# Sparse attention: value and output matrix applied ahead of the weighted sum, sum and add by tile, expert choice two steps behind

### Which function is being tuned?

```python
q = summaries @ Wq + bq
k = summaries @ Wk + bk
v = summaries @ Wv + bv
scores = jnp.einsum('bnd,bmd->bnm', q, k) / math.sqrt(d_)
scores = scores + causal
topk_vals, topk_idx = jax.lax.top_k(scores, K)               # K = 8
sparse = jnp.full_like(scores, -jnp.inf).at[bi, ri, topk_idx].set(topk_vals)
attn = jax.nn.softmax(sparse, axis=-1)
out = jnp.einsum('bnm,bmd->bnd', attn, v)
return out @ Wo + bo
...
logits = x_flat @ router_w.T + router_b
routed_idx = jnp.argmax(logits, axis=-1)
```

### What does the change do?

`weighted` and `projected` are replaced: `values` multiplies the transposed tokens `yT` by `WVO` in banks 0 and 1, ScalarE copies the products to `YV`, and `weighted`, now by tile, sums them in banks 6 and 7, only over the key tiles up to its own. Three of a batch's four tiles are summed in the batch's own step, the fourth at the start of the next. The reciprocal, the add and the statistics are done by tile. `Y` has two buffers instead of three. Expert choice trails by two steps instead of three.

```diff
-        Y, yT, qT = sb("Y", [P, 3, TB, E]), ...
+        Y, yT, qT = sb("Y", [P, 2, TB, E]), ...
-        pT, avT = sb("pT", [P, TB, S]), sb("avT", [P, EC, S])
+        pT, YV = sb("pT", [P, TB, S]), sb("YV", [P, 2, TB, E])
...
-            def weighted(b, d):
-                pe.wait_ge(p_copied, b * TB + TB)
-                pe.wait_ge(q_ready, min(b + 2, B) * EC)
-                for k in range(TB):
-                    last = nc.tensor.matmul(g.PS[:, d, k * P:S], Y[:, b % 3, k, d * P:(d + 1) * P], pT[:, k, k * P:S],
-                                            start=(k == 0), stop=(k == TB - 1))
-                last.then_inc(av_done, 1)
-
-            def projected(b):
-                pe.wait_ge(av_ready, b * EC + EC)
-                if b > 1:
+            def values(b):
+                pe.wait_ge(q_ready, b * EC + EC)
+                for t in range(TB):
+                    for d in range(EC):
+                        last = nc.tensor.matmul(g.PS[:, t // 2, t % 2 * E:(t % 2 + 1) * E], yT[:, b % 2, d, t * P:(t + 1) * P],
+                                                WVO[:, d], start=(d == 0), stop=(d == EC - 1), skip_group_check=True)
+                    if t % 2:
+                        last.then_inc(v_done, 1)
+
+            def weighted(b, t):
+                n = b * TB + t
+                pe.wait_ge(p_copied, n + 1)
+                pe.wait_ge(v_ready, b * EC + EC)
+                if t < 2 and b > 1:
                     pe.wait_ge(l_read, b - 1)
-                for t in range(TB):
-                    n = b * TB + t
-                    if n > 1:
-                        pe.wait_ge(added, n - 1)
-                    for d in range(EC):
-                        last = nc.tensor.matmul(g.PS[:, 6 + t % 2, 0:E], avT[:, d, t * P:(t + 1) * P], WVO[:, d],
-                                                start=(d == 0), stop=(d == EC - 1))
-                    last.then_inc(o_done, 1)
+                if n > 1:
+                    pe.wait_ge(added, n - 1)
+                for k in range(t + 1):
+                    last = nc.tensor.matmul(g.PS[:, 6 + t % 2, 0:E], pT[:, k, t * P:(t + 1) * P], YV[:, b % 2, k],
+                                            start=(k == 0), stop=(k == t))
+                last.then_inc(o_done, 1)
...
             queries(0)
+            values(0)
             scores(0, 0)
             scores(0, 1)
             for s in range(B):
                 if s > 0:
-                    weighted(s - 1, 0)
+                    weighted(s - 1, 3)
                 scores(s, 2)
-                if s > 0:
-                    weighted(s - 1, 1)
-                if s > 2:
-                    turn_routed(s - 3)
+                if s > 1:
+                    turn_routed(s - 2)
                 turn_probs(s, 0)
                 if s + 1 < B:
                     turn(s + 1)
                 scores(s, 3)
-                if s > 2:
-                    logits(s - 3)
+                if s > 1:
+                    logits(s - 2)
                 turn_probs(s, 1)
                 if s + 1 < B:
                     queries(s + 1)
-                if s > 0:
-                    projected(s - 1)
+                weighted(s, 0)
+                weighted(s, 1)
                 turn_probs(s, 2)
                 if s + 1 < B:
+                    values(s + 1)
                     scores(s + 1, 0)
+                weighted(s, 2)
                 turn_probs(s, 3)
                 if s + 1 < B:
                     scores(s + 1, 1)
-            for d in range(EC):
-                weighted(B - 1, d)
-            turn_routed(B - 3)
-            logits(B - 3)
-            projected(B - 1)
-            turn_routed(B - 2)
-            logits(B - 2)
-            turn_routed(B - 1)
-            logits(B - 1)
+            weighted(B - 1, 3)
+            for b in range(B - 2, B):
+                turn_routed(b)
+                logits(b)
...
+            def copy_values(b):
+                for n in range(EC):
+                    act.wait_ge(v_done, b * EC + n + 1)
+                    if b > 1:
+                        act.wait_ge(o_done, (b - 1) * TB)
+                    nc.scalar.activation(YV[:, b % 2, 2 * n:2 * n + 2], g.PS[:, n, :].rearrange("p (t e) -> p t e", e=E), ACT.Copy
+                                         ).then_inc(v_ready, 1)
...
                 largest(s, 0)
                 largest(s, 1)
                 kept(s, 0)
+                if s > 0:
+                    add(s - 1, 3)
                 largest(s, 2)
                 kept(s, 1)
+                inverse(s, 0)
+                inverse(s, 1)
+                if s > 0:
+                    count(s - 1, 3)
                 if s + 2 < B:
                     norms(s + 2)
                 largest(s, 3)
                 kept(s, 2)
-                if s > 2:
-                    pick(s - 3)
+                if s > 1:
+                    pick(s - 2)
                 kept(s, 3)
-                inverse(s)
+                inverse(s, 2)
+                add(s, 0)
+                add(s, 1)
+                inverse(s, 3)
+                count(s, 0)
+                count(s, 1)
                 if s > 0:
-                    add(s - 1)
-                if s > 1:
-                    routed(s - 2)
-            pick(B - 3)
-            add(B - 1)
-            routed(B - 2)
+                    routed(s - 1)
+                add(s, 2)
+                count(s, 2)
+            add(B - 1, 3)
+            count(B - 1, 3)
             pick(B - 2)
             routed(B - 1)
             pick(B - 1)
```

More of the change, by code:

```diff
@@ L1901, in sparse_attention @@
         mask = sb("mask", [P, P])
-        Y, yT, qT = sb("Y", [P, 3, TB, E]), sb("yT", [P, 2, EC, S]), sb("qT", [P, 2, EC, S])
+        Y, yT, qT = sb("Y", [P, 2, TB, E]), sb("yT", [P, 2, EC, S]), sb("qT", [P, 2, EC, S])
         scrap, shift = sb("scrap", [P, TB, E]), sb("shift", [P, B, TB])
@@ L1915, in sparse_attention @@
             "s_done", "s_copied", "topped", "top_ready", "replaced", "exped", "p_ready", "p_turned", "p_copied"))
-        av_done, av_ready, inverted, o_done, added, counted = (sem(n) for n in (
-            "av_done", "av_ready", "inverted", "o_done", "added", "counted"))
+        v_done, v_ready, inverted, o_done, added, counted = (sem(n) for n in (
+            "v_done", "v_ready", "inverted", "o_done", "added", "counted"))
         r_scaled, r_normed, r_turned, r_copied, l_done, l_read, ln_chain, picked = (sem(n) for n in (
@@ L1949, in turn @@
                 pe.wait_ge(normed, b * TB + TB)
-                if b == 1:
-                    pe.wait_ge(q_ready, EC)
-                if b > 1:
-                    pe.wait_ge(av_ready, (b - 1) * EC)
-                turn_batch(pe, nc, g, Y[:, b % 3], 0, turned)
+                if b > 0:
+                    pe.wait_ge(v_ready, b * EC)
+                turn_batch(pe, nc, g, Y[:, b % 2], 0, turned)
             def queries(b):
@@ L1984, in turn_probs @@
                 last.then_inc(p_turned, 1)
-            def weighted(b, d):
-                pe.wait_ge(p_copied, b * TB + TB)
-                pe.wait_ge(q_ready, min(b + 2, B) * EC)
-                for k in range(TB):
-                    last = nc.tensor.matmul(g.PS[:, d, k * P:S], Y[:, b % 3, k, d * P:(d + 1) * P], pT[:, k, k * P:S],
-                                            start=(k == 0), stop=(k == TB - 1))
-                last.then_inc(av_done, 1)
-            def projected(b):
-                pe.wait_ge(av_ready, b * EC + EC)
-                if b > 1:
-                    pe.wait_ge(l_read, b - 1)
-                for t in range(TB):
-                    n = b * TB + t
-                    if n > 1:
-                        pe.wait_ge(added, n - 1)
-                    for d in range(EC):
-                        last = nc.tensor.matmul(g.PS[:, 6 + t % 2, 0:E], avT[:, d, t * P:(t + 1) * P], WVO[:, d],
-                                                start=(d == 0), stop=(d == EC - 1))
-                    last.then_inc(o_done, 1)
+            def values(b):
[11 more added lines that the diff above has]
+                if t < 2 and b > 1:
+                    pe.wait_ge(l_read, b - 1)
+                if n > 1:
[4 more added lines that the diff above has]
+                last.then_inc(o_done, 1)
             def turn_routed(b):
@@ L2101, in copy_probs @@
                 act.wait_ge(p_turned, b * TB + t + 1)
-                if t == 0 and b > 0:
-                    act.wait_ge(av_done, b * EC)
+                if b > 0:
+                    act.wait_ge(o_done, b * TB)
                 nc.scalar.activation(pT[:, 0:t + 1, t * P:(t + 1) * P],
@@ L2122, in _ @@
             copy_queries(0)
+            copy_values(0)
             copy_scores(0, 0)
@@ L2127, in _ @@
                 exponentials(s, 1)
-                if s > 0:
-                    copy_weighted(s - 1, 0)
                 copy_scores(s, 2)
-                if s > 0:
-                    copy_weighted(s - 1, 1)
```

(32 more changed lines are left out.)

### Where does the old version spend its time?

How to read it: one execution, slowest core, us unless ns; L and a number is a source line. 1 busy time by engine, 2 the same in 40 slices (tenths; PEclk the granted TensorE clock), 3 DMA queues, 4 the chain that set the end, 5 groups by cost and what they waited for, 6 DMA issues and landing times. The chain is left out here.

```text
span 1749.9 us, 27751 instructions
## 1 busy us (share of the span) xinstructions
PE 1168.3 (67%) x7405; PEld 656.6 (38%) x7448; DVE 1311.5 (75%) x2244; ACT 707.1 (40%) x1721; POOL 588.0 (34%) x984
## 2 busy tenths in 40 slices
PE   0004665467777599994688898659996999603860
PEld 0003444222222133332355555335554677503750
DVE  4698999788888699996989989369876686432532
ACT  0004222489999500001266667635443444101220
POOL 5342222443232100003256667645431222243016
PEclk9998768555555555556999999969998999756985
DMA  3436000111111111112222221050000000025965
GB/s 69 51 61 72 27 28 24 40 34 33 36 30 36 34 42 48 42 42 91 52 63 62 64 62 45 26 187 6 1 1 2 1 1 1 0 87 173 300 223 178
DMA packets 98386, 103.88 MB, mean 59 GB/s; under 512 B 13144, under 2 KB 94296, under 8 KB 98304
## 3 DMA queue, kind: packets, MB, share of 16 engines
q1 hardware_dynamic: 76240, 73.38, 15.4%
q0 software_dynamic: 4656, 12.72, 3.4%
q10 hardware_dynamic: 17408, 16.78, 2.9%
HBM read 68.10 MB, written 34.73 MB: 59 GB/s over the span
## 5 line engine op out<-in xcount | busy, mean ns | idle before, releaser
L887 DVE TENSOR_REDUCE neg_max<-PS 128x256 f32 (+3 forms) x512 | 385.9, 820 | 36.9 <-PE PS L808 34.8
L1333 DVE TENSOR_REDUCE m_q_max<-PS 128x4 f32<-128x512 f32 (+2 forms) x192 | 194.6, 1043 | 27.9 <-PE PS L1059 23.3
L920 ACT ACTIVATE PS<-PS,neg_max 128x384 f32<-128x384 f32 (+2 forms) x384 | 213.0, 560 | 3.2 <-DVE neg_max L887 0.6
L1304 ACT ACTIVATE m_probs<-PS 128x512 int8<-128x512 f32 (+1 forms) x352 | 175.2, 569 | 80.2 <-PE PS L1059 80.1
L1194 POOL CAST m_steps<-m_probs 128x2048 bf16<-128x2048 int8 (+3 forms) x128 | 165.7, 1322 | 116.7 <-ACT m_probs L1304 113.8
L804 PE MATMUL PS<-sa_qk 32*128 32x384 bf16 (+3 forms) x512 | 114.3, 443 | 71.5 <-ACT PS L920 62.9
L1052 PE MATMUL PS<-mq_other,mq_own 128*128 128x256 bf16 (+3 forms) x505 | 103.5, 308 | 51.0 <-DVE m_q_max L1333 39.6
L804 PE MATMUL PS<-sb_qk 32*128 32x256 bf16 (+3 forms) x512 | 114.2, 443 | 8.7 <-DMA sb_qk<-KT 6.2
L932 POOL TENSOR_TENSOR sa_narrow<-sa_narrow 128x256 f32<-128x256 f32 (+2 forms) x192 | 69.2, 361 | 149.6 <-ACT sa_narrow L914 120.2
L1052 PE MATMUL PS<-mk_other,mk_own 128*128 128x256 bf16 (+3 forms) x485 | 108.4, 298 | 10.7 <-ACT m_probs L1304 5.1
L808 PE MATMUL PS<-mask_k,ident 128*128 128x128 bf16 x512 | 101.2, 301 | 0.0
(11 more groups left out here) (433 smaller groups left out, 2649.5 us busy)
## 6 DMA issues: line engine op xcount, KB each, us to landing
e_w<-in_L_ffn_weights SPq DMA_DIRECT2D x64, 192.0 KB, 4.0
YS<-f_zero SPq DMA_DIRECT2D x16, 512.0 KB, 6.6
e_y<-YS ACTq DMA_DIRECT2D x32, 256.0 KB, 4.8
RS<-e_res ACTq DMA_DIRECT2D x32, 256.0 KB, 4.3
sa_qk<-QT SPq DMA_DIRECT2D x32, 128.0 KB, 2.1
sa_qk<-KT SPq DMA_DIRECT2D x32, 128.0 KB, 2.1
sb_qk<-QT SPq DMA_DIRECT2D x32, 128.0 KB, 2.1
sb_qk<-KT SPq DMA_DIRECT2D x32, 128.0 KB, 2.1
```

Of the source, the lines that this page charges most:

```text
L887: nc.vector.tensor_reduce(out[:, t, bass.ds(b * HG + hg, 1), h:h + 2].rearrange("p g h -> p (g h)"), g.PS[:, 2 * (u % SETS):2 * (u % SETS) ...
L920: last = nc.scalar.activation(bank, bank, ACT.Exp, bias=at(out), accum_out=at(sums))
L1304: nc.scalar.activation(key_tile(probs, h, t)[:, heads[0]:heads[-1] + 1], g.PS[:, WEIGHED + at % 3, 0:len(heads) * w].rearrange("p (n c) -> ...
L1333: v.tensor_reduce(out=q_max[:, half, t, hg * HG + heads[0]:hg * HG + heads[-1] + 1], in_=banks.rearrange("p b (n c) -> p b n c", c=w) if p ...
```

### What were the times without the change?

| | |
|---|---|
| median of three runs | 1749.79 us |
| the profiled execution, its own time | 1751.81 us |
| its span | 1749.9 us |
| PE busy over the span | 1168.3 us (67%) |
| DVE busy over the span | 1311.5 us (75%) |
| ACT busy over the span | 707.1 us (40%) |
| POOL busy over the span | 588.0 us (34%) |
| first and last transfer of scores to SBUF (L2089) | 1341.3 and 1487.5 us |

### What was expected?

PE was taken to bound the steady steps, busy 18.00 of 18 us, so only the stage's end could gain: 14 - 9 + 2 - 1, about 6 us, giving 1743.5 us, range 1738 to 1750.

### Faster or slower?

The kernel needs nearly the same time, 0.35% less.

The changed kernel takes 1748.66 us (median of 20 runs, 1743.89 to 1754.5), the kernel before 1755.0 us (20 runs, 1747.19 to 1761.48). The ratio is 0.9965 with a 95% interval of 0.9952 to 0.9978: 6.1 us faster, 3.9 to 8.4. The median of before in these 20 runs is 5 us above that of the first three, so it is the ratio that counts, not the changed kernel's time alone.

The account below looks back on a forecast made before the run.

Parts of the forecast that it names:

- PE bounds the full steps: Steady part of the stage: PE busy 18.00 of 18 us, DVE 14.40; a steady step should last as long as before.
- The time from the last copy of the probabilities to the last choice: End of the stage: 34.7 us before, about 20.5 us after, so the tail loses 14 us.
- The chain: After the last copy: last tile's 8 instructions 1.9 us, add and count 1, POOL 6.4, last batch's routing 10.
- POOL's chain: End of the stage, from 1512.17 to 1518.50: 6.4 us, nearly hiding the routing of the batch before.
- About 9 us of that work: Tail work moved into full PE: output-matrix product 3.7 us, three tiles' weighted sum 2.8, routing's logits 1.9 and transposes 0.9.
- 2 us of it falling into waits: First two steps: about 2 us of the 9 us of moved work falls into waits of PE.
- The sum: Moved work 9 us, about 2 us of it falling into waits, new waits 1 us or a little more.
- One batch's routing: Full steps: one more batch's routing adds 1.9 us of logits and 0.9 us of transposes to PE.
- The new waits: Each step: short waits, as DVE has adds between two maxima; 0.2 us a step, 1 us or a little more in all.
- The way to slower: PE's weighted sum waits for DVE's logits read, 2 us late in six steps: costs 12 us, 1755 us; slower 0.09.

### Why the prediction came true, and what carries the gain

The stage is counted here from the end of the first queries of the sparse attention to the end of the last choice of experts. Its tail begins where PE starts the scores of the last batch's third tile; what lies ahead of it are the steps, one for each batch. The routing of a batch is the transposes of its normed tokens, its logits and the choice.

The main cause: the gain is a shorter end of the stage, and it needs the choice of experts one step nearer. At the end nothing but the last batches' work is left, and each engine waits for another; one batch's routing and one batch's product with the output matrix are no longer in it. The tail fell from 50.7 to 33.6 us, and the steps before it grew from 140.4 to 152.2 us. With the values ahead and the sum by tile, but the choice put back to three steps behind, the tail took 40.5 us and the steps 151.2, and the kernel 1.0001 of the time before (0.9983 to 1.0018): those parts take 10.2 us off the tail, put 10.8 into the steps and alone bring nothing. The nearer choice takes 6.9 us more off the tail, about 3 of them clock, for 1 us in the steps. With the old products and the choice two steps behind, arranged so that no step gets a long wait, the kernel took 0.998 of the time before (0.9962 to 0.9998). Both together give 0.9965 (0.9952 to 0.9978).

Point by point:

- PE bounds the full steps and the change doesn't lighten it. Right: 21.1 us a step before, 21.0 to 21.5 after, with PE busy for all but 0.3 us of any.
- The time from the last copy of the probabilities to the last choice falls from 34.7 to 20.5 us. Right in the main: 34.3 and 20.4. The row that the 34.7 was counted from holds two copies, and the last starts 0.4 us later. The chain was the one forecast: eight instructions, one add, the norm's scales on POOL, one routing of 10 us. POOL's chain was put at 6.4 us, where its rows give 6.3, and took 5.8; the routing of the batch before hid under it but for 0.7 us.
- About 9 us of that work enters the steps, 2 us of it falling into waits, and 1 us of new waits comes on top; 8 us in all. It measured 8.6 us (156.8 us before, 165.3 after, from the end of the first queries to that last copy). The sum was 0.6 us off, and its terms were less sound than the sum; that they made up for each other was luck. One batch's routing was priced at 2.8 us. In the changed kernel it costs a step 1.1, and in the kernel before it cost 1.8 (19.3 us without one, 21.1 with one), as PE waits for other engines in a step that has none. The steps without one are longer than before, 20.4 against 19.3 us, with a wait of PE of 1.3 us for a copy of the probabilities, and that was not in the sum. Nor did 2 us of the first two steps' work fall into waits: they got 4.5 and 1.0 us longer, and the first product of values, 3.6 us, stands at the very start of the stage with nothing beside it to fill.
- The new waits were put at 0.2 us a step. They were 0.0 to 0.5: with the read of the logits moved ahead of the last maximum, every full step took 21.00 us. The way to slower, that the weighted sum waits for DVE to read the logits, was a real wait, but of at most half a microsecond in a full step, and of 1.0 us in the last one, where it was priced at 2.
- What the prediction did not see is that the shape of a step decides more than what it holds. Values ahead with the sum left a step behind, and choice three steps behind, took 1.0064 of the time before (1.0039 to 1.0088), as each full step then waits 1.6 us for an add; with the sum and the adds by tile, and the choice as far behind, it was 1.0001. The choice two steps behind in the old order, with the routing's transposes taken from between two dependent operations and the choice ahead of the adds, took 1.0043 (1.0023 to 1.0062), at 23.0 us a step. Summing a tile in its own step is one way to spread the adds; moving both operations back into better places in the old order was another, at 21.4 to 21.5 us a step.

6 us were forecast for the stage, 5.3 us measured in it, and 6.1 us by the ratio of the runs. The predicted 1743.5 us lies 5 us under the measured median because it was counted from the first three runs of the kernel before, whose median is 5 us under that of all its 20; the measured ratio makes 1743.7 us of those three runs' 1749.79. The measured 1748.66 us is inside the range of 1738 to 1750 us by little.

What stays open is how the 0.35% divides between the two parts. The intervals of 0.998 and 0.9965 overlap, and the profiled tails hold 1 to 3 us of clock that one execution has and another has not. The nearer choice alone is barely clear of no gain: its ratio says 0.4 to 6.7 us, the one profiled stage 0.2 us. (For the changed kernel and the four other variants that were timed, stage and ratio agree within 1.3 us.) Nor is it shown that values ahead add something to the nearer choice. The stages say so, 190.9 against 185.8 us, but about 3.4 of these 5.1 us are clock: 1.6 in the projection of the last step, 0.9 each in the transposes and the logits of the last batch but one.

### What carries over to other kernels?

When one engine fills every step of a pipeline, look at its end: work that is taken out of the drain and put into a full step costs what it takes on the full engine, and saves a chain across all engines. The two can cancel: with values ahead and the sum by tile alone, 10.2 us left the end and 10.8 us entered the steps. How far each consumer trails sets how many rounds of it are left for the drain, so one step less is worth a look, provided that its inputs come early enough. When such a stage is rearranged, keep something between each product and what waits for its copy; here an order without it, which also had the adds wait behind the choice, cost 1.9 us in each full step, over the stage more than the whole gain, and rearranging both gave 1.5 us of it back.

### What did the hardware show?

TensorE's granted clock moved the tail by microseconds from one execution to the next. The windows of the changed kernel's tail (length, then busy time and instructions of PE, PEld, DVE, ACT and POOL, granted clock, share and GB/s of DMA):

```profile
1492.00:1502.00 10.00, 9.97 (x53) 7.75 (x51) 5.29 (x22) 4.94 (x11) 0.09 (x1) 1.00 0.00 0
1502.00:1511.00 9.00, 6.06 (x37) 5.00 (x37) 7.91 (x25) 2.83 (x7) 5.12 (x22) 1.00 0.01 2
1511.00:1521.00 10.00, 5.78 (x32) 4.88 (x32) 3.77 (x11) 1.16 (x3) 4.45 (x22) 0.79 0.00 0
1521.00:1531.00 10.00, 5.58 (x24) 5.05 (x24) 3.38 (x10) 1.20 (x2) 0.00 (x0) 0.50 0.00 1
```

The same kernel's logits, of 16 instructions, and transposes, of eight:

```profile
1502.12 1.97 PE L2021 MATMUL PS<-t_rw,t_rT 128*128 128x32 f32 x16 [0.15 <-ACT t_rT L2116]
...
1513.86 1.06 PE L2011 MATMUL PS<-identf,YA 128*128 128x128 f32 x8 [0.74 <-DVE H L2198]
1515.72 2.72 PE L2021 MATMUL PS<-t_rw,t_rT 128*128 128x32 f32 x16 [0.80 <-ACT t_rT L2116]
1522.28 1.97 PE L2011 MATMUL PS<-identf,YA 128*128 128x128 f32 x8 [3.84 <-DVE YA L244]
```

The clock falls in the third window, during the logits at 1515.72 (2.72 us, where the same took 1.97 at full clock), after PE had been busy for only 6.06 of the 9.00 us of the second. In the last window it is at its lower level, 1.2 GHz, and eight transposes take 1.97 us that took 1.06 us at 1514. At the start of the stage the eight instructions of the first queries took 5.21, 5.46, 5.48, 5.50, 5.64, 5.81 and 6.67 us in seven executions. The same for a later batch take 3.60 us at full clock. The first ones run at the lower level or while the clock rises, at another moment each time (granted clock 0.63 over 1331 to 1340 us in the kernel before, 0.50 over 1332 to 1341 us with the choice three steps behind). The Trainium skill, TensorE: Matmul & The Clock Gate, section "Part 1: The HAM clock gate", says that the gate is at half rate by default and that activity releases it; by that, these rows agree. This is why the stages above are counted from the end of the first queries.
